# Two fused LoRA layers: order and shape of the first loads, and an uneven split of F

## The chip, the cores and the metric

One Trainium2 chip, one core. The metric is the device time of one launch in microseconds (us), median of several runs; lower is better. TensorE does the matmuls (PE in the profile; PEld is its weight load), VectorE (DVE) and ScalarE (ACT) the elementwise work, GpSimd (POOL) some of it, SyncE (SP) issues transfers.

## The reference

```python
x2 = cond(x)            # x: (8, 128, 512)
#   base = x @ W.T
#   logits = x @ Wr.T + 5 * one_hot(language id); gates = softmax of the top 2 of 8
#   h = x @ A.T (8 experts x rank 16)
#   cond = base + 2 * (h * gates) @ B
out = x + ffn(x2)
#   base = x2 @ W_base.T + b_base
#   gate = softmax(x2 @ W_gate.T); thr = sigmoid(x2 @ W_thr.T + b_thr) / 8
#   weights = max(gate - thr, 0), normalised
#   ffn = base + 2 * ((x2 @ A2.T) * weights) @ B2
```

All of it in float32; the only inputs that are not float32 are the language ids.

## The kernel before, in words

There are 1024 tokens, T = 8 tiles of 128, and every model dimension is 512, cut into K = 4 or Q = 4 slices of 128. The two base layers are folded: x2 is never formed. The kernel first computes F = W^T x M2^T, where M2 has the 138 narrow rows of layer 2 (8 x 16 of A2, 8 gates, 1 threshold, 1 padding; N2 = 138) and the 512 rows of W_base, 650 columns of F in all, with an identity added for the residual x. Then xn = x times the 274 narrow columns of [M1 F] gives layer 1's h and logits and layer 2's share from x (`x_narrow`), G = B1^T x M2^T (`g_mm`) carries layer 1's LoRA part into layer 2, and `out_x` and `out_lora` add up the 512 wide columns of each token tile.

Each float32 operand is split into a rounded float32r part (`_hi`) and the rest (`_lo`), and each product is three matmuls: hi x hi, hi x lo, lo x hi. So W and M2 have to be loaded, cast (W_hi on VectorE, M2T_hi on ScalarE) and subtracted (W_lo and M2T_lo on VectorE, `minus`) before they are read.

The F product contracts over the 512 rows o of W and M2, in slices q = 0 to 3. Its 650 columns are in two parts, `PART`, since a PSUM bank holds 512: 324 and 326 columns, each for k = 0 to 3, in eight banks (`F_BANK`). Per slice TensorE does 24 matmuls (`f_pass`, line 338): 8 of W_hi with M2T_hi, then 16 that mix in M2T_lo and W_lo. The host packs W as [128, 4, 512], so that W[p, q, :] is row q x 128 + p of the matrix, and M2T (650 wide) and B1 (128 wide) alike.

Order around the change: SP issues M2T of slice 0 in its two parts, then W and M2T of slices 1 to 3, then x block 0, M1, x blocks 1 to 3, B1, the ids, the threshold's bias, B2 and the bias. ScalarE issues the two halves of W's slice 0 (`W_HALF`, line 239). TensorE first does WARM_UP = 7 matmuls on a tile of zeros (VectorE's first memset) and 8 matmuls of `shifted_ident` that start the banks of F (`f_identity`, line 345), then the slices. ScalarE casts M2T part by part, then all four blocks of x and M1, and then copies F out of PSUM: part 0 for four k (`f_part(0, k)`), then in turn one k of part 1 and one tile of xn (`xn_copy`). VectorE does W_hi, M2T_lo, W_lo slice by slice, then `x_low(0)`, M1's low part, `x_low(1)`, F_lo of part 0, `x_low(2)`, `x_low(3)`, F_lo of part 1, and the gates. The first `x_narrow` waits for F_lo of its k; `x_narrow(t)` reads block t // 2 of x.

Of the kernel before, what the change touches and what calls it, by code (L numbers as in the profile page):

```python
# [36 lines left out]
MAX_THRESHOLD = 0.125  # L37
MASKED = -3.0e38
EXP_FINITE = 87.0
WARM_UP = 7  # L40


def adaln_ffn_kernel(nc, xT, itok, W, M1T, M2T, B1, B2T, b_base, b_thr, out):
    CHUNKS, _, K, CT = xT.shape
    _, Q, D = W.shape
# [9 lines left out]
    PAIR = 2  # L55
    NX = N1 + N2
    NF = NX + O
    CUT = (N2 + O) // 4 * 2
    PART = [(0, CUT), (CUT, N2 + O)]
    W_HALF = [(0, D // 2), (D // 2, D)]  # L60
    WIDE = max(b - a for a, b in PART)
    assert ER == P and out.shape[0] == T * P

    out_tiles = out.rearrange("(t p) o -> t p o", p=P)

    ctx = ExitStack()
    with ctx:
        def sb(name, shape, dt=F32):
            return ctx.enter_context(nc.sbuf_tensor(name, shape, dt))

        def sem(name):
# [11 lines left out]
        itok_sb = sb("itok_sb", [P, T], I32)  # L83


        zeros = sb("zeros", [P, P], BF16)
        ident = sb("ident", [P, P])
        shifted_ident = sb("shifted_ident", [P, 2 * WIDE + P], BF16)
        xT_hi = sb("xT_hi", [P, K, T * P], F32R)
# [67 lines left out]
        m2_hi, m1_hi, x_hi, f_hi, xn_sc, gn_sc, g_hi, hg_sc, hg_hi, hw_hi, exp1, exp2 = map(sem, (  # L157
            "m2_hi", "m1_hi", "x_hi", "f_hi", "xn_sc", "gn_sc", "g_hi", "hg_sc", "hg_hi", "hw_hi", "exp1", "exp2"))

        zeros_set, w_hi, w_lo, m2_lo, m1_lo, x_lo, f_lo, g_lo, hg_lo, hw_lo = map(sem, (  # L160
            "zeros_set", "w_hi", "w_lo", "m2_lo", "m1_lo", "x_lo", "f_lo", "g_lo", "hg_lo", "hw_lo"))
        gap_set, hg_set, y2_set, shift_set, hw_set, out_set, step_done = map(sem, (
            "gap_set", "hg_set", "y2_set", "shift_set", "hw_set", "out_set", "step_done"))

# [14 lines left out]

        @block.sync  # L180
        def _(sp):
            for i, (a, b) in enumerate(PART):
                sp.dma_start(M2T_sb[:, 0, a:b], M2T[:, 0, a:b]).then_inc(ld_m2_part[i], 16)
            for q in range(1, Q):
                sp.dma_start(W_sb[:, q, :], W[:, q, :]).then_inc(ld_w[q - 1], 16)
                sp.dma_start(M2T_sb[:, q, :], M2T[:, q, :]).then_inc(ld_m2[q - 1], 16)
            sp.dma_start(xT_sb[:, :, chunk_tok(0)], xT[0]).then_inc(ld_x[0], 16)
            sp.dma_start(M1T_sb[:, :, :], M1T).then_inc(ld_m1, 16)
            for c in range(1, CHUNKS):
                sp.dma_start(xT_sb[:, :, chunk_tok(c)], xT[c]).then_inc(ld_x[c], 16)  # L190
            sp.dma_start(B1_sb[:, :, :], B1).then_inc(ld_b1, 16)
            sp.dma_start(itok_sb[:, :], itok.broadcast_to([P, T])).then_inc(ld_itok, 16)
            sp.dma_start(bthr_sb[:, :], b_thr.broadcast_to([P, 1])).then_inc(ld_bthr, 16)
            sp.dma_start(B2T_sb[:, :], B2T).then_inc(ld_b2, 16)
            sp.dma_start(b_sb[:, :], b_base.broadcast_to([P, O])).then_inc(ld_b, 16)

            with sp.Fori(0, T - 2) as t:
                sp.wait_ge(out_set, t + 1)
                sp.dma_start(out_tiles[bass.ds(t, 1)], out_sb[:, bass.ds(t, 1), :]).then_inc(stored, 16)
            sp.wait_ge(out_set, T - 1)  # L200
            sp.dma_start(out_tiles[T - 2], out_sb[:, T - 2, :]).then_inc(stored, 16)
            for h in range(2):
                half = slice(h * HALF, (h + 1) * HALF)
                sp.wait_ge(out_set, T + h)
                sp.dma_start(out_tiles[T - 1, :, half], out_sb[:, T - 1, half]).then_inc(stored, 16)

            sp.wait_ge(stored, 16 * (T + 1))
# [27 lines left out]

        @block.scalar
        def _(act):
            for h, (a, b) in enumerate(W_HALF):
                act.dma_start(W_sb[:, 0, a:b], W[:, 0, a:b]).then_inc(ld_w_half[h], 16)  # L239
            nc.scalar.preload_act_table(ACT.Exp)  # L240

            def copy(dst, src):

                return nc.scalar.copy(dst, src)  # L244

            for q in range(Q):
                for i, (a, b) in enumerate(PART):
                    if q == 0:
                        act.wait_ge(ld_m2_part[i], 16)
                    elif i == 0:  # L250
                        act.wait_ge(ld_m2[q - 1], 16)
                    copy(M2T_hi[:, q, a:b], M2T_sb[:, q, a:b]).then_inc(m2_hi, 1)
            for c in range(CHUNKS):
                act.wait_ge(ld_x[c], 16)
                copy(xT_hi[:, :, chunk_tok(c)], xT_sb[:, :, chunk_tok(c)]).then_inc(x_hi, 1)
                if c == 0:
                    act.wait_ge(ld_m1, 16)
                    copy(F_hi[:, :, 0:N1], M1T_sb[:, :, :]).then_inc(m1_hi, 1)

            def f_part(i, k):  # L260

                a, b = PART[i]
                act.wait_ge(f_mm, i * K + k + 1)
                copy(F_hi[:, k, N1 + a:N1 + b], bank[F_BANK[i][k]][:, 0:b - a]).then_inc(f_hi, 1)

            for k in range(K):
                f_part(0, k)

            def xn_copy(t):

                act.wait_ge(xn_mm, t + 1)
                copy(xn[:, t, :], bank[XN_BANK[t % 2]][:, 0:NX]).then_inc(xn_sc, 1)

            def hgT_copy(g):

                act.wait_ge(hg_T, g + 1)
                copy(hgT[:, group_tok(g)], bank[TR_BANK[g]][:, :]).then_inc(hg_sc, 1)
                copy(hgT_hi[:, group_tok(g)], bank[TR_BANK[g]][:, :]).then_inc(hg_hi, 1)

            def exp_gap(g):  # L280

                act.wait_ge(gap_set, g + 1)
                nc.scalar.activation(egap[:, g * GROUP:(g + 1) * GROUP], gap[:, g * GROUP:(g + 1) * GROUP],
                                     ACT.Exp).then_inc(exp1, 1)

            def exp_shifted(g):

                act.wait_ge(shift_set, 2 * (g + 1))
                nc.scalar.activation(ex[:, g * GROUP:(g + 1) * GROUP, :], shifted[:, g * GROUP:(g + 1) * GROUP, :],
                                     ACT.Exp).then_inc(exp2, 1)  # L290

            def hwT_copy(g):

                act.wait_ge(hw_T, g + 1)
                copy(hwT_hi[:, group_tok(g)], bank[TR_BANK[g]][:, :]).then_inc(hw_hi, 1)

            for t in range(GROUP):
                f_part(1, t)
                xn_copy(t)
            exp_gap(0)  # L300

            act.wait_ge(g_mm, 1)
            copy(G_narrow[:, :], bank[G_BANK[0]][:, 0:N2]).then_inc(gn_sc, 1)
            copy(G_hi[:, 0:CUT - N2], bank[G_BANK[0]][:, N2:CUT]).then_inc(g_hi, 1)
            act.wait_ge(g_mm, 2)
            copy(G_hi[:, CUT - N2:O], bank[G_BANK[1]][:, 0:N2 + O - CUT]).then_inc(g_hi, 1)
            for t in range(GROUP, T):
                xn_copy(t)
            hgT_copy(0)
            exp_gap(1)  # L310
            hgT_copy(1)
            exp_shifted(0)
            hwT_copy(0)
            exp_shifted(1)
            hwT_copy(1)
# [3 lines left out]
        def _(pe):  # L319
# [8 lines left out]

            pe.wait_ge(zeros_set, 1)
            for _ in range(WARM_UP):
                nc.tensor.matmul(bank[0][:, 0:P], zeros[:, :], zeros[:, :], start=True, stop=True)


            def f_pass(q, k, i, W_part, M2T_part, last=False):
# [13 lines left out]
                for k in range(K):  # L350
                    f_identity(k, i)

            for q in range(Q):

                for i in range(2):
                    pe.wait_ge(m2_hi, 2 * q + i + 1)
                    for k in range(K):
                        if i == 0 and q == 0 and k * P in (a for a, _ in W_HALF):
                            pe.wait_ge(w_hi, 1 + k * P * 2 // D)
                        elif i == 0 and k == 0:  # L360
                            pe.wait_ge(w_hi, q + 2)
                        f_pass(q, k, i, W_hi, M2T_hi)
                pe.wait_ge(w_lo, q + 1)
                for i in range(2):
                    pe.wait_ge(m2_lo, 2 * q + i + 1)
                    for k in range(K):
# [134 lines left out]
        def _(dve):  # L501
# [15 lines left out]
            def over_rank(v):  # L517
                return v.unsqueeze(3).broadcast_to([P, v.shape[1], E, R])

            nc.vector.memset(zeros[:, :], 0.0).then_inc(zeros_set, 1)  # L520
            nc.vector.memset(shifted_ident[:, :], 0.0).then_inc(shifted_zero, 1)
            for q in range(Q):
                if q == 0:
                    for h, (a, b) in enumerate(W_HALF):
                        dve.wait_ge(ld_w_half[h], 16)
                        nc.vector.tensor_copy(W_hi[:, 0, a:b], W_sb[:, 0, a:b]).then_inc(w_hi, 1)  # L526
                else:
                    dve.wait_ge(ld_w[q - 1], 16)
                    nc.vector.tensor_copy(W_hi[:, q, :], W_sb[:, q, :]).then_inc(w_hi, 1)
                for i, (a, b) in enumerate(PART):  # L530
                    dve.wait_ge(m2_hi, 2 * q + i + 1)
                    minus(M2T_lo[:, q, a:b], M2T_sb[:, q, a:b], M2T_hi[:, q, a:b]).then_inc(m2_lo, 1)
                    if i == 0:
                        dve.wait_ge(w_hi, q + 2)
                        minus(W_lo[:, q, :], W_sb[:, q, :], W_hi[:, q, :]).then_inc(w_lo, 1)

            def x_low(c):
                dve.wait_ge(x_hi, c + 1)
# [190 lines left out]
```

## Time and profile before

| | |
|---|---|
| median of 3 runs | 77.58 us (77.48 to 77.68) |
| the profiled execution | 77.65 us |
| its span, first to last instruction | 75.9 us |
| TensorE busy | 71.1 us (94% of the span), 425 matmuls |
| VectorE, ScalarE, GpSimd busy | 42.7, 20.0, 6.0 us |
| read from and written to HBM | 5.55 MB, 2.10 MB |

The profile has one execution. Its page gives busy times and the chain of work that ended last; the trace behind it can be asked for single instructions, for the DMA rate in fine slices and for windows of the span. A wait is named by what ended it ("[1.12 <-DMA M2T_sb]" is 1.12 us of idle time that a transfer ended). Instructions of one engine overlap a little at their ends, and matmuls are pipelined: the cost of one in a row of many is the distance between starts and not its duration.

### The profile page before, as it was taken

What the parts mean: (1) busy time and instruction counts of PE and PEld (TensorE: products, weight loads), DVE (VectorE), ACT (ScalarE), POOL (GpSimd) and SP (SyncE); (2) the same over time, 40 slices, a digit from 0 to 9 for tenths busy, and PEclk for the clock granted to TensorE, in tenths of its full rate; (3) what the DMA queues carried; (4) which work ended last, traced back from release to release, by engine and by line L of the source; (5) the groups of instructions that cost most, each with busy time, mean ns of one, the idle gap of its engine ahead of it and who ended that gap; (6) DMA issues with size and microseconds to landing.
All of it is one profiled execution on the core that took longest, in us unless ns stands there. A gap on an engine that the chain in (4) does not pass through costs nothing.

```text
span 75.9 us, 1148 instructions
## 1 busy us (share of the span) xinstructions
PE 71.1 (94%) x425; PEld 63.4 (84%) x425; DVE 42.7 (56%) x122; ACT 20.0 (26%) x43; POOL 6.0 (8%) x13
## 2 busy tenths in 40 slices
PE   4958999999999999999999999999999999999960
PEld 3518999999999999999888889888888878998850
DVE  2029889870899868900689838919726030303460
ACT  1541356677833414222710060030011000000000
POOL 2400000002993000000000000000000000000000
PEclk9999999999999999999999999999999999999999
DMA  0899999998000000000000000000022302030364
GB/s 6 217 286 289 394 389 365 348 349 285 6 0 0 0 0 0 4 0 9 0 0 0 0 0 0 0 0 0 0 76 71 138 28 110 0 138 0 138 247 167
DMA packets 5716, 7.70 MB, mean 102 GB/s; under 512 B 720, under 2 KB 3536, under 8 KB 5712
## 3 DMA queue, kind: packets, MB, share of 16 engines
q1 hardware_dynamic: 5424, 7.38, 29.1%
q10 hardware_dynamic: 288, 0.26, 1.1%
q8 instruction: 3, 0.05, 0.3%
q14 instruction: 1, 0.01, 0.0%
HBM read 5.55 MB, written 2.10 MB: 101 GB/s over the span
## 4 chain that ended last, share of the span: by engine, by line
PE 89%; DMA 6%; DVE 1%; ACTq 1%; issue 0%
PE bank L323 65%; PE bank L338 19%; DMA W_sb<-in_W_dram 6%; PE bank L423 2%; PE bank L393 2%; DVE xT_sb L677 1%; ACTq L239 1%; DVE W_hi L526 0%
## 5 line engine op out<-in xcount | busy, mean ns | idle before, releaser
L323 PE MATMUL bank<-F_hi,xT_hi 128*128 128x274 f32 (+2 forms) x68 | 23.1, 339 | 0.0
L323 PE MATMUL bank<-F_hi,xT_lo 128*128 128x274 f32 (+2 forms) x68 | 22.6, 332 | 0.0
L323 PE MATMUL bank<-F_lo,xT_hi 128*128 128x274 f32 (+2 forms) x68 | 22.6, 332 | 0.0
L323 PEld LDWEIGHTS bank<-F_hi,xT_lo 128*128 128x128 f32 x68 | 12.8, 189 | 1.2
L323 PEld LDWEIGHTS bank<-F_lo,xT_hi 128*128 128x128 f32 x68 | 12.9, 189 | 1.0
L323 PEld LDWEIGHTS bank<-F_hi,xT_hi 128*128 128x128 f32 x68 | 12.8, 189 | 1.0
L651 DVE TENSOR_TENSOR xT_sb<-bank,b_sb 128x512 f32<-128x512 f32 x7 | 4.8, 690 | 10.9 <-PE bank L323 10.9
L338 PE MATMUL bank<-M2T_lo,W_hi 128*128 128x324 f32 (+1 forms) x32 | 9.7, 314 | 0.0
L338 PE MATMUL bank<-M2T_hi,W_lo 128*128 128x324 f32 (+1 forms) x32 | 9.6, 312 | 0.0
L338 PE MATMUL bank<-M2T_hi,W_hi 128*128 128x324 f32 (+1 forms) x32 | 5.8, 317 | 1.1 <-DVE W_hi L526 1.1
L338 PEld LDWEIGHTS bank<-M2T_hi,W_hi 128*128 128x128 f32 x32 | 4.9, 188 | 1.9 <-ACT M2T_hi L244 1.0
L512 DVE TENSOR_TENSOR xT_lo<-xT_sb,xT_hi 128x1024 fp32r<-128x1024 f32 x4 | 6.0, 1531 | 0.7 <-ACT xT_hi L244 0.7
L338 PEld LDWEIGHTS bank<-M2T_lo,W_hi 128*128 128x128 f32 x32 | 6.0, 188 | 0.1
L338 PEld LDWEIGHTS bank<-M2T_hi,W_lo 128*128 128x128 f32 x32 | 6.0, 188 | 0.0
L244 ACT COPY xn<-bank 128x274 f32<-128x274 f32 x8 | 3.1, 389 | 8.3 <-PE bank L323 8.3
L244 ACT CAST M2T_hi<-M2T_sb 128x324 fp32r<-128x324 f32 (+1 forms) x8 | 3.4, 463 | 5.6 <-DMA M2T_sb<-in_M2T_dram 5.6
L244 ACT CAST xT_hi<-xT_sb 128x1024 fp32r<-128x1024 f32 x4 | 4.2, 1050 | 2.1 <-DMA xT_sb<-in_xT_dram 2.1
L512 DVE TENSOR_TENSOR F_lo<-bank,F_hi 128x324 fp32r<-128x324 f32 (+1 forms) x8 | 3.5, 488 | 2.1 <-ACT F_hi L244 2.1
L512 DVE TENSOR_TENSOR M2T_lo<-M2T_sb,M2T_hi 128x324 fp32r<-128x324 f32 (+1 forms) x8 | 4.0, 494 | 0.6 <-ACT M2T_hi L244 0.6
L244 ACT CAST hwT_hi<-bank 128x512 fp32r<-128x512 f32 x2 | 1.2, 586 | 11.0 <-PE bank L393 11.0
L323 PE MATMUL bank<-G_lo,hgT_hi 128*128 128x512 f32 (+1 forms) x9 | 3.3, 369 | 0.0
L323 PE MATMUL bank<-G_hi,hgT_hi 128*128 128x512 f32 (+1 forms) x9 | 3.3, 368 | 0.0
(95 smaller groups left out, 91.6 us busy)
## 6 DMA issues: line engine op xcount, KB each, us to landing
xT_sb<-in_xT_dram SPq DMA_DIRECT2D x4, 512.0 KB, 8.9
out_dram<-xT_sb SPq DMA_DIRECT2D x7, 256.0 KB, 2.0
M2T_sb<-in_M2T_dram SPq DMA_DIRECT2D x3, 325.0 KB, 6.5
W_sb<-in_W_dram SPq DMA_DIRECT2D x3, 256.0 KB, 6.1
M1T_sb<-in_M1T_dram SPq DMA_DIRECT2D x1, 272.0 KB, 7.7
W_sb<-in_W_dram ACTq DMA_DIRECT2D x2, 128.0 KB, 4.0
B_sb<-in_B_dram SPq DMA_DIRECT2D x1, 256.0 KB, 8.6
B2T_sb<-in_B2T_dram SPq DMA_DIRECT2D x1, 256.0 KB, 6.6
```

The costliest lines, as they stand in the source:

```text
L239: act.dma_start(W_sb[:, 0, a:b], W[:, 0, a:b]).then_inc(ld_w_half[h], 16)
L244: return nc.scalar.copy(dst, src)
L323: mm = nc.tensor.matmul(dst, lhsT, rhs, start=first and n == 0, stop=last and n == len(terms) - 1)
L338: return nc.tensor.matmul(bank[F_BANK[i][k]][:, 0:b - a], W_part[:, q, k * P:(k + 1) * P], M2T_part[:, q, a:b], start=False, stop=last)
L393: last = nc.tensor.transpose(bank[TR_BANK[g]][:, i * P:(i + 1) * P], h[:, g * GROUP + i, :], ident[:, :])
L423: last = nc.tensor.matmul(bank[Y2_BANK[j % 2]][:, i * N2:(i + 1) * N2], hgT[:, tok(PAIR * j + i)], G_narrow[:, :], start=True, stop=True)
L512: return nc.vector.tensor_tensor(lo, whole, hi.bitcast(F32), ALU.subtract)
L651: nc.vector.tensor_tensor(out_sb[:, t, :], bank[OUT_BANK[t % RING]][:, :], b_sb[:, :], ALU.add).then_inc(out_set, 1)
L677: nc.vector.tensor_tensor(out_sb[:, T - 1, half], bank[HALF_BANK[h]][:, 0:HALF], b_sb[:, half], ALU.add).then_inc(out_set, 1)
```

## The change

- The row (p, q) of W, M2T and B1 in memory is no longer taken as partition p of slice q. The memory is read as 512 rows one behind the other, and slice q is rows q x 128 to q x 128 + 127, side by side. A slice of W is then one piece of 256 KB instead of 128 rows 8 KB apart, one of M2T 325 KB instead of rows 10.4 KB apart. The contraction over o takes its 512 rows in another order, the same one in all three operands. B1's tile has four pieces of 512 B for each partition, where it had one of 2 KB.
- F's parts are 240 and 410 columns instead of 324 and 326. G, cut at the same place, too.
- All loads are issued by SP: M2T part 0, W's two halves, M2T part 1, then as before.
- TensorE's slice 0 goes by what has arrived: part 0 with the first half of W, with the second half, then part 1. VectorE's W_lo of slice 0 is two halves.
- ScalarE casts x block 2 behind F's part 0 and x block 3 behind xn(1).
- WARM_UP is 10, on the constant 1.0 that the program sets up anyway; the tile of zeros is gone.

SP's first issues, before and then in the change (names as in the code; the numbers are partitions x elements of the tile):

```order
L183 DMA M2T_sb<-in_M2T_dram 128x324
L183 DMA M2T_sb<-in_M2T_dram 128x326
L185 DMA W_sb<-in_W_dram 128x512
L186 DMA M2T_sb<-in_M2T_dram 128x650
L185 DMA W_sb<-in_W_dram 128x512
```

```order
L187 DMA M2T_sb<-in_M2T_dram 128x240
L191 DMA W_sb<-in_W_dram 128x256 x2
L187 DMA M2T_sb<-in_M2T_dram 128x410
L194 DMA W_sb<-in_W_dram 128x512
L195 DMA M2T_sb<-in_M2T_dram 128x650
L194 DMA W_sb<-in_W_dram 128x512
```

The two halves of W came from ScalarE and stand now between M2T's parts, so each load behind them is issued two places later on SP.

TensorE's slice 0, before (from its first real matmul) and then in the change:

```order
L338 MATMUL bank<-M2T_hi,W_hi 128x324 [waits w_hi,m2_hi]
L338 MATMUL bank<-M2T_hi,W_hi 128x324
L338 MATMUL bank<-M2T_hi,W_hi 128x324 [waits w_hi]
L338 MATMUL bank<-M2T_hi,W_hi 128x324
L338 MATMUL bank<-M2T_hi,W_hi 128x326 [waits m2_hi]
L338 MATMUL bank<-M2T_hi,W_hi 128x326 x3
L338 MATMUL bank<-M2T_lo,W_hi 128x324 [waits m2_lo,w_lo]
L338 MATMUL bank<-M2T_hi,W_lo 128x324
```

```order
L350 MATMUL bank<-M2T_hi,W_hi 128x240 [waits w_hi,m2_hi]
L350 MATMUL bank<-M2T_hi,W_hi 128x240
L350 MATMUL bank<-M2T_lo,W_hi 128x240 [waits m2_lo]
L350 MATMUL bank<-M2T_lo,W_hi 128x240
L350 MATMUL bank<-M2T_hi,W_lo 128x240 [waits w_lo]
L350 MATMUL bank<-M2T_hi,W_lo 128x240
L350 MATMUL bank<-M2T_hi,W_hi 128x240 [waits w_hi,m2_hi]
L350 MATMUL bank<-M2T_hi,W_hi 128x240
L350 MATMUL bank<-M2T_lo,W_hi 128x240 [waits m2_lo]
L350 MATMUL bank<-M2T_lo,W_hi 128x240
```

Six matmuls need only the first half of W and the narrow part of M2T; before it was two.

ScalarE around the F copies, in the change (before, all four casts of x stood ahead of the four of F's part 0):

```order
L251 CAST xT_hi<-xT_sb 128x4x256 [waits ld_x1]
L251 CAST F_hi<-bank 128x240 [waits f_mm] x4
L251 CAST xT_hi<-xT_sb 128x4x256 [waits ld_x2]
L251 CAST F_hi<-bank 128x410 [waits f_mm]
L251 COPY xn<-bank 128x274 [waits xn_mm]
L251 CAST F_hi<-bank 128x410 [waits f_mm]
L251 COPY xn<-bank 128x274 [waits xn_mm]
L251 CAST xT_hi<-xT_sb 128x4x256 [waits ld_x3]
```

Blocks 2 and 3 of x now stand behind work that waits for TensorE.

```diff
 EXP_FINITE = 87.0
-WARM_UP = 7
+WARM_UP = 10
+NARROW_PART = 240
...
     NF = NX + O
-    CUT = (N2 + O) // 4 * 2
+    CUT = max(NARROW_PART, N2)
     PART = [(0, CUT), (CUT, N2 + O)]
...
     out_tiles = out.rearrange("(t p) o -> t p o", p=P)
+    W_rows = W.rearrange("p q d -> (p q) d").rearrange("(q p) d -> q p d", p=P)
+    M2T_rows = M2T.rearrange("p q n -> (p q) n").rearrange("(q p) n -> q p n", p=P)
+    B1_rows = B1.rearrange("p q e -> (p q) e").rearrange("(q p) e -> p q e", p=P)
...
-        zeros = sb("zeros", [P, P], BF16)
         ident = sb("ident", [P, P])
...
-        zeros_set, w_hi, w_lo, m2_lo, m1_lo, x_lo, f_lo, g_lo, hg_lo, hw_lo = map(sem, (
-            "zeros_set", "w_hi", "w_lo", "m2_lo", "m1_lo", "x_lo", "f_lo", "g_lo", "hg_lo", "hw_lo"))
+        w_hi, w_lo, m2_lo, m1_lo, x_lo, f_lo, g_lo, hg_lo, hw_lo = map(sem, (
+            "w_hi", "w_lo", "m2_lo", "m1_lo", "x_lo", "f_lo", "g_lo", "hg_lo", "hw_lo"))
         gap_set, hg_set, y2_set, shift_set, hw_set, out_set, step_done = map(sem, (
...
         def _(sp):
-            for i, (a, b) in enumerate(PART):
-                sp.dma_start(M2T_sb[:, 0, a:b], M2T[:, 0, a:b]).then_inc(ld_m2_part[i], 16)
+            def load_m2_part(i):
+                a, b = PART[i]
+                sp.dma_start(M2T_sb[:, 0, a:b], M2T_rows[0, :, a:b]).then_inc(ld_m2_part[i], 16)
+
+            load_m2_part(0)
+            for h, (a, b) in enumerate(W_HALF):
+                sp.dma_start(W_sb[:, 0, a:b], W_rows[0, :, a:b]).then_inc(ld_w_half[h], 16)
+            load_m2_part(1)
             for q in range(1, Q):
-                sp.dma_start(W_sb[:, q, :], W[:, q, :]).then_inc(ld_w[q - 1], 16)
-                sp.dma_start(M2T_sb[:, q, :], M2T[:, q, :]).then_inc(ld_m2[q - 1], 16)
+                sp.dma_start(W_sb[:, q, :], W_rows[q]).then_inc(ld_w[q - 1], 16)
+                sp.dma_start(M2T_sb[:, q, :], M2T_rows[q]).then_inc(ld_m2[q - 1], 16)
             sp.dma_start(xT_sb[:, :, chunk_tok(0)], xT[0]).then_inc(ld_x[0], 16)
...
                 sp.dma_start(xT_sb[:, :, chunk_tok(c)], xT[c]).then_inc(ld_x[c], 16)
-            sp.dma_start(B1_sb[:, :, :], B1).then_inc(ld_b1, 16)
+            sp.dma_start(B1_sb[:, :, :], B1_rows).then_inc(ld_b1, 16)
             sp.dma_start(itok_sb[:, :], itok.broadcast_to([P, T])).then_inc(ld_itok, 16)
...
         def _(act):
-            for h, (a, b) in enumerate(W_HALF):
-                act.dma_start(W_sb[:, 0, a:b], W[:, 0, a:b]).then_inc(ld_w_half[h], 16)
             nc.scalar.preload_act_table(ACT.Exp)
...
                     copy(M2T_hi[:, q, a:b], M2T_sb[:, q, a:b]).then_inc(m2_hi, 1)
-            for c in range(CHUNKS):
+            def x_high(c):
                 act.wait_ge(ld_x[c], 16)
                 copy(xT_hi[:, :, chunk_tok(c)], xT_sb[:, :, chunk_tok(c)]).then_inc(x_hi, 1)
-                if c == 0:
-                    act.wait_ge(ld_m1, 16)
-                    copy(F_hi[:, :, 0:N1], M1T_sb[:, :, :]).then_inc(m1_hi, 1)
+
+            x_high(0)
+            act.wait_ge(ld_m1, 16)
+            copy(F_hi[:, :, 0:N1], M1T_sb[:, :, :]).then_inc(m1_hi, 1)
+            x_high(1)
...
                 f_part(0, k)
+            x_high(2)
...
                 xn_copy(t)
+                if t == 1:
+                    x_high(3)
             exp_gap(0)
...
-            pe.wait_ge(zeros_set, 1)
+            ones = nc.const_aps.tensor(1.0, [P, P], BF16)
             for _ in range(WARM_UP):
-                nc.tensor.matmul(bank[0][:, 0:P], zeros[:, :], zeros[:, :], start=True, stop=True)
+                nc.tensor.matmul(bank[0][:, 0:P], ones, ones, start=True, stop=True)
...
-            for q in range(Q):
-
+            for h in range(2):
+                ks = range(h * K // 2, (h + 1) * K // 2)
+                pe.wait_ge(m2_hi, 1)
+                pe.wait_ge(w_hi, h + 1)
+                for k in ks:
+                    f_pass(0, k, 0, W_hi, M2T_hi)
+                pe.wait_ge(m2_lo, 1)
+                for k in ks:
+                    f_pass(0, k, 0, W_hi, M2T_lo)
+                pe.wait_ge(w_lo, h + 1)
+                for k in ks:
+                    f_pass(0, k, 0, W_lo, M2T_hi)
+            pe.wait_ge(m2_hi, 2)
+            for k in range(K):
+                f_pass(0, k, 1, W_hi, M2T_hi)
+                f_pass(0, k, 1, W_lo, M2T_hi)
+            pe.wait_ge(m2_lo, 2)
+            for k in range(K):
+                f_pass(0, k, 1, W_hi, M2T_lo)
+
+            for q in range(1, Q):
+
+                pe.wait_ge(w_hi, q + 2)
                 for i in range(2):
...
                     for k in range(K):
-                        if i == 0 and q == 0 and k * P in (a for a, _ in W_HALF):
-                            pe.wait_ge(w_hi, 1 + k * P * 2 // D)
-                        elif i == 0 and k == 0:
-                            pe.wait_ge(w_hi, q + 2)
                         f_pass(q, k, i, W_hi, M2T_hi)
-                pe.wait_ge(w_lo, q + 1)
+                pe.wait_ge(w_lo, q + 2)
                 for i in range(2):
...
-            nc.vector.memset(zeros[:, :], 0.0).then_inc(zeros_set, 1)
             nc.vector.memset(shifted_ident[:, :], 0.0).then_inc(shifted_zero, 1)
-            for q in range(Q):
-                if q == 0:
-                    for h, (a, b) in enumerate(W_HALF):
-                        dve.wait_ge(ld_w_half[h], 16)
-                        nc.vector.tensor_copy(W_hi[:, 0, a:b], W_sb[:, 0, a:b]).then_inc(w_hi, 1)
-                else:
-                    dve.wait_ge(ld_w[q - 1], 16)
-                    nc.vector.tensor_copy(W_hi[:, q, :], W_sb[:, q, :]).then_inc(w_hi, 1)
-                for i, (a, b) in enumerate(PART):
-                    dve.wait_ge(m2_hi, 2 * q + i + 1)
-                    minus(M2T_lo[:, q, a:b], M2T_sb[:, q, a:b], M2T_hi[:, q, a:b]).then_inc(m2_lo, 1)
-                    if i == 0:
-                        dve.wait_ge(w_hi, q + 2)
-                        minus(W_lo[:, q, :], W_sb[:, q, :], W_hi[:, q, :]).then_inc(w_lo, 1)
+            def m2_low(q, i):
+                a, b = PART[i]
+                dve.wait_ge(m2_hi, 2 * q + i + 1)
+                minus(M2T_lo[:, q, a:b], M2T_sb[:, q, a:b], M2T_hi[:, q, a:b]).then_inc(m2_lo, 1)
+
+            for h, (a, b) in enumerate(W_HALF):
+                dve.wait_ge(ld_w_half[h], 16)
+                nc.vector.tensor_copy(W_hi[:, 0, a:b], W_sb[:, 0, a:b]).then_inc(w_hi, 1)
+                if h == 0:
+                    m2_low(0, 0)
+                dve.wait_ge(w_hi, h + 1)
+                minus(W_lo[:, 0, a:b], W_sb[:, 0, a:b], W_hi[:, 0, a:b]).then_inc(w_lo, 1)
+            m2_low(0, 1)
+            for q in range(1, Q):
+                dve.wait_ge(ld_w[q - 1], 16)
+                nc.vector.tensor_copy(W_hi[:, q, :], W_sb[:, q, :]).then_inc(w_hi, 1)
+                m2_low(q, 0)
+                dve.wait_ge(w_hi, q + 2)
+                minus(W_lo[:, q, :], W_sb[:, q, :], W_hi[:, q, :]).then_inc(w_lo, 1)
+                m2_low(q, 1)
...
```

## Rows read from the trace of the kernel before

**Rows 1.** The page: busy time of each engine, share of the span, instructions.

```profile
PE 71.1 (94%) x425; PEld 63.4 (84%) x425; DVE 42.7 (56%) x122; ACT 20.0 (26%) x43; POOL 6.0 (8%) x13
```

**Rows 2.** The chain that ended last, in order of time: start us, us, what.

```profile
1.15 4.41 DMA W_sb<-in_W_dram
...
5.59 0.30 DVE W_hi L526
...
5.93 14.41 PE bank L338 x94
...
39.39 0.94 PE bank L423 x8
40.33 2.79 PE bank L323 x12
```

**Rows 3.** Timeline, first 8 us: start us, us, engine, line, op, [idle <-releaser].

```profile
0.74 0.88 SPq L183 DMA_DIRECT2D M2T_sb<-in_M2T_dram  x2
...
4.06 0.46 ACT L244 CAST M2T_hi<-M2T_sb 128x324 fp32r<-128x324 f32 x1 [1.12 <-DMA M2T_sb<-in_M2T_dram]
...
4.26 0.30 DVE L526 CAST W_hi<-W_sb 128x256 fp32r<-128x256 f32 x1 [2.90 <-DMA W_sb<-in_W_dram]
...
4.70 0.53 PE L338 MATMUL bank<-M2T_hi,W_hi 128*128 128x324 f32 x2 [0.41 <-DVE W_hi L526]
...
5.80 0.49 DVE L512 TENSOR_TENSOR M2T_lo<-M2T_sb,M2T_hi 128x324 fp32r<-128x324 f32 x1
...
6.20 0.68 DVE L512 TENSOR_TENSOR W_lo<-W_sb,W_hi 128x512 fp32r<-128x512 f32 x1
...
7.44 0.83 ACT L244 CAST M2T_hi<-M2T_sb 128x324 fp32r<-128x324 f32 x2 [1.60 <-DMA M2T_sb<-in_M2T_dram]
```

**Rows 4.** Timeline, TensorE's identity matmuls.

```profile
1.95 2.35 PE L345 MATMUL bank<-shifted_ident 128*128 128x324 bf16 x8
```

**Rows 5.** Windows A:B: length, busy (instructions) by engine, granted clock, DMA share, GB/s.

```profile
0.90:1.95 1.05, 0.93 (x8) 0.67 (x8) 0.42 (x2) 0.29 (x1) 0.35 (x2) 1.00 0.26 18
1.95:4.30 2.35, 2.34 (x8) 1.03 (x8) 0.04 (x1) 1.23 (x2) 0.79 (x4) 1.00 0.84 218
...
6.94:9.43 2.49, 2.49 (x18) 2.49 (x17) 2.19 (x6) 0.83 (x2) 0.00 (x0) 1.00 1.02 374
```

**Rows 6.** Timeline, TensorE: end of F, first x_narrow, and 256-column matmuls.

```profile
17.80 0.31 PE L338 MATMUL bank<-M2T_lo,W_hi 128*128 128x324 f32 x1
...
20.03 0.31 PE L338 MATMUL bank<-M2T_hi,W_lo 128*128 128x326 f32 x1
20.18 0.29 PE L323 MATMUL bank<-F_hi,xT_hi 128*128 128x274 f32 x1
...
65.74 0.28 PE L323 MATMUL bank<-F_hi,xT_hi 128*128 128x256 f32 x1
...
67.42 0.28 PE L323 MATMUL bank<-F_hi,xT_lo 128*128 128x256 f32 x1
```

**Rows 7.** DMA rate in 40 slices, 1.9 to 5.9 and 18 to 20; the last load.

```profile
GB/s 124 96 132 132 229 106 80 83 57 132 225 348 400 377 403 352 316 308 211 182 210 235 239 219 358 326 259 372 323 339 337 375 268 268 305 264 363 307 275 228
...
GB/s 287 328 656 205 410 205 287 246 205 328 164 205 164 123 123 41 123 41 82 82 41 41 41 0 41 0 41 0 0 0 0 0 0 0 0 0 0 0 0 0
...
b_sb<-in_b_base_dram SPq DMA_DIRECT2D x1, 256.0 KB, 6.7
```

**Rows 8.** Timeline: x blocks 1 to 3, issue, cast and subtraction.

```profile
6.33 3.55 SPq L190 DMA_DIRECT2D xT_sb<-in_xT_dram  x3
...
14.84 1.05 ACT L244 CAST xT_hi<-xT_sb 128x1024 fp32r<-128x1024 f32 x1 [0.65 <-DMA xT_sb<-in_xT_dram]
...
15.92 1.23 DVE L512 TENSOR_TENSOR xT_lo<-xT_sb,xT_hi 128x1024 fp32r<-128x1024 f32 x1 [0.38 <-ACT xT_hi L244]
...
20.82 3.59 DVE L512 TENSOR_TENSOR xT_lo<-xT_sb,xT_hi 128x1024 fp32r<-128x1024 f32 x2
```

**Rows 9.** Timeline, GpSimd: B1's low part.

```profile
19.24 1.30 POOL L233 TENSOR_TENSOR B_lo<-B_sb,B_hi 128x512 fp32r<-128x512 f32 x1
```

## The prediction

> **What bounds the kernel now.** The page first. TensorE has work for 71.1 us of a 75.9 us span [rows 1]: hardly any idle time is left to remove except at the start. The chain of waits says where. It runs through a load of half a slice of W (issued at 1.15, landed 4.41 us later, at 5.56), the cast of that half on VectorE, and from 5.93 through TensorE alone: 94 matmuls of the F product in 14.41 us, then x times F and so on to the last sum [rows 2]. So a change to the program helps only if it (a) brings the end of the F product forward or (b) shortens the matmuls behind it, and it hurts if it opens a hole in them. 0.3% (0.23 us) is about what a measurement of this kernel can tell from no change.
>
> The timeline of the first 8 us shows what the F product waits for [rows 3]. ScalarE starts its cast of the first part of M2 at 4.06, when the load has landed; VectorE casts the first half of W at 4.26; TensorE starts 2 matmuls at 4.70, and then nothing until the second half of W has been cast (5.59 + 0.29). The clock is not the limit there: the 8 identity matmuls before took 2.35 us, some 0.29 each for 324 columns, near the 0.27 of 1.2 GHz [rows 4], while the windows list the granted clock as 1.00 even there [rows 5]; the steady F matmuls come every (20.03 - 17.80) / 15 = 0.149 us [rows 6], which is 2.4 GHz, and so do those behind 5.93 (14.41 / 94 = 0.153).
>
> **The matmuls.** Before, 24 matmuls per slice, 12 of 324 and 12 of 326 columns: 24 x 0.149 = 3.57 us. Now 12 of 240 and 12 of 410. Spacing for 256 columns is (67.42 - 65.74) / 14 = 0.120 us [rows 6]; the slope to 325 columns is (0.149 - 0.120) / 69 = 0.42 ns a column, so 240 columns take 0.113. The 12 matmuls of 512 columns take 2.79, or 0.2325 each [rows 2]; interpolating, 410 columns take 0.186. A pair is 0.299 against 0.298: no change, 3.59 us per slice. Is there a floor under narrow matmuls? The 138-column group in the chain comes at 0.94 / 8 = 0.1175 [rows 2]. That bounds the loss: 48 narrow matmuls of F and 12 of G by up to 0.004, and with the 0.120 of 256 columns as a floor by 0.007: 0 to 0.4 us. I take 0, since 240 is much nearer to 256, which lies on the slope.
>
> **The loads.** Before, M2's first part (SP) and W's first half (ACT) start at 0.74 and interleave with the two others, so none is ready early. Now they go in the order of need on one queue: M2 first part (960 B x 128 = 123 kB), W halves (131 kB each), M2 second part (210 kB). How fast do bytes arrive? The fine slices of the DMA rate from 1.9 on are 0.1 us each [rows 7]: 252 kB by 3.3, and 19 kB before 1.95 [rows 5]. The first 254 kB have thus moved by 3.25, and all 595 kB of slice 0 by 4.46 (252 + 268 to 4.3, then 358 and 326 GB/s). From the last byte to the landing: the last load is issued at 13.11 and lands 6.7 later, at 19.81, while its packets end at about 19.3 (slices of 0.05 us) [rows 7]: 0.5 us. If the rate stays, W's first half is there at L0 = 3.8 (4.24 before) and M2's second part at Lm = 5.0 (5.38 before, and W's second half at 5.56). Slice 1 is complete after the same bytes in the same order, so its M2 lands at 7.43 as before (the cast at 7.44 waits for it [rows 3]). The identities (2600 columns, as before) start at 1.95 [rows 4] and wait for VectorE's memset of shifted_ident and POOL's select: one memset less and a longer one cancel, three more warm-up matmuls fill that wait: nothing. They are through at 4.1, ahead of L0 + 0.31.
>
> **Three chains to the end of F**, with VectorE's subtractions at 0.49 for 324 and 0.68 for 512 columns [rows 3] (so 240: 0.41, 256: 0.42, 410: 0.58), each starting some 0.09 before the last one ends (5.80 + 0.49 against 6.20), and casts of 256 columns at 0.30:
> 1. From L0: cast done at L0 + 0.31, M2_lo at + 0.63, W_lo at + 0.96; TensorE runs two matmuls behind each and has done six at + 1.23. The second half's cast ends at + 1.17, its W_lo at + 1.50, so six more are done at + 1.91. Then 12 x 0.186 and three slices of 3.59: L0 + 1.91 + 2.23 + 10.77 = L0 + 14.9 = 18.7.
> 2. From Lm: ScalarE's cast of 410 columns (0.46 for 324 [rows 3], some 0.53) and a hand-over, 0.6; + 2.23 + 10.77 = Lm + 13.6 = 18.6.
> 3. From slice 1's M2 at 7.43: a cast of 240 columns (0.4) and hand-over, then three slices: 7.43 + 0.47 + 10.77 = 18.67.
> The latest is 18.7; F ended at 20.18 (the first matmul of x times F). One more 0.1 for groups that start late (of the 14.41 us before, 94 x 0.149 = 14.0 are matmuls): the F product ends at 18.8, **1.4 us earlier**.
>
> **What could be late next.** x times F needs F_lo, and VectorE does x_low(1) ahead of it: the second block of x lands at 14.83, its cast runs at 14.84, the subtraction at 15.92 for 1.23 [rows 8], so F_lo(0) is there at 17.06 + 0.40 and the first matmul at 17.5 at the earliest; the others follow every 0.32 while TensorE needs one in 0.38. 18.8 is above it. ScalarE's casts of x blocks 2 and 3 go behind F's first part and behind xn(1): the x_lo blocks are read by token tiles 4 and 6, behind the G product, 9 us and more after 18.8; VectorE needs 2 x 1.23, or the 3.59 that they took beside POOL [rows 8]. xn(2) and F's second part wait up to 1.05 us for the cast of block 3, and are read by tile 4 and by out_x(0), over 4 us later. B1 in pieces of 512 B instead of 2 KB may land up to 1 us late; POOL is done with it at 19.24 + 1.30 = 20.5 [rows 9], and TensorE asks at 24.9 instead of 26.3. SP issues two more loads ahead of the rest (0.88 / 2 = 0.44 us each [rows 3]), but the later ones are held back by the DMA engines (three x issues take 3.55 us, busy share 1.02 behind 6.94 [rows 5, 8]): nothing. G_hi, of 102 and 410 columns, has VectorE's gates before it. Everything later is anchored to TensorE and moves with it. Sum: 77.65 (span 75.9 and 1.75 around it) - 1.4 = 76.25; the median of 77.58 is 0.07 lower, so **76.2 us**.
>
> **Issue against packets.** The rows say that the two queues gained nothing: both first loads were issued at 0.74 and landed 3.3 and 3.5 later. The Trainium skill ("DMA: Bandwidth & Descriptors", Issuing engines are not separate DMA queues) has the same, and that several issuers save the sequencer's issue time; this speaks against the change, which gives that time up. By it W's first half would be 0.44 later than its bytes allow, L0 = 4.2 and the end of F 19.1, a time of 76.6 instead of 76.2.
>
> **Rivals.**
> A. The forecast: three chains near 18.7. Own range 75.8 to 76.7. Chance 0.60.
> B. One queue starts slower: loads are issued at 0.74, 1.18, 1.62 and 2.06, and the first microsecond moves only 57 to 229 GB/s [rows 7]. At worst L0 is 4.24 + 0.44 = 4.68 and F ends at 19.6: 77.0 to 77.1. Against it: data starts 1 us behind the issue, so there is a load in hand. 0.17.
> C. The rows side by side load faster. The rate was 218 GB/s between 1.95 and 4.30, and 374 between 6.94 and 9.43 [rows 5]. At 374 from 1.8 the 254 kB land at 3.0 and slice 1 (1.19 MB) at 5.5; then x_low(1) is the wall, 17.5 to 18.1: 75.0 to 75.6. Against it: the later slices, 8 and 10 KB apart as well, did reach 374. 0.14.
> D. Slower: the new order of rows loads worse, and the second block of x is late. F_lo needs x_low(1), at 2.7 us behind the landing, so the point is 20.18 - 2.7 = 17.5, against 14.83 now. The 2.95 MB between 6.94 and 14.83 would have to come 28% slower (3.1 us): F's first use at 20.6, 78.1 us. For it only that the layout is new and that the DMA engines are full. 0.04.
> E. The start is bound by something else: L0 at 5.3 (20.18 - 14.9) would give no change, 77.6; it takes loads 1.5 us later than worked out. 0.05, of it 0.03 within 0.3%.
>
> **The numbers.** Faster by over 0.3%: A, B, C and the rest of E, 0.93; within: 0.03; slower: D, 0.04. The range reaches to the bound of B and into C: 75.3 to 77.0.
>
> **What would show it.** Right: VectorE's first cast of W at 3.6 to 4.0, ScalarE's 410-column cast near 5.0, slice 1 starting on TensorE at 7.8 to 8.2, the first matmul of x times F at 18.5 to 19.0, and from there the same 53 us to the end. Narrow and wide matmuls spaced 0.113 and 0.186. Wrong: a first cast behind 4.3, a hole in TensorE between 8 and the end, x_low(1) ending behind 18.4, or a spacing of 0.12 for 240 columns.

## The result, and the profile after

| | before | the change |
|---|---|---|
| executions compared | 20 | 20 |
| median | 78.97 us | 76.65 us |
| lowest, highest | 77.48, 79.53 | 75.96, 77.42 |
| the profiled execution (its span) | 77.65 us (75.9) | 76.21 us (74.4) |
| first matmul of x times F | 20.18 [rows 6] | 18.78 |

The ratio of the two kernels is 0.986 (95% interval 0.983 to 0.989): 1.1 us faster, where 1.4 was forecast. The ratio compares only the executions within 1.5% of the fastest of their kernel: 14 of the 20 of before, all at 78.8 or above, are left out, and 4 of the change (77.34 to 77.42); over all executions the medians lie 2.3 us apart. Why both numbers differ from 1.4 is the main finding below.

The chain that ended last, in the change (start us, us, what):

```profile
0.78 1.23 PE bank L345 x10
2.01 2.29 PE bank L357 x8
4.30 14.64 PE bank L350 x96
18.94 15.84 PE bank L335 x120
```

No transfer is left in it. Before, it began with 4.41 us of a load [rows 2]; now TensorE is its own bound from 0.78 on. The timeline of the same execution shows the start:

```profile
2.85 0.39 ACT L251 CAST M2T_hi<-M2T_sb 128x240 fp32r<-128x240 f32 x1 [0.83 <-DMA M2T_sb<-in_M2T_dram]
...
3.38 0.29 DVE L557 CAST W_hi<-W_sb 128x256 fp32r<-128x256 f32 x1 [2.02 <-DMA W_sb<-in_W_dram]
...
3.83 0.89 PE L350 MATMUL bank<-M2T_hi,W_hi 128*128 128x240 f32 x2
...
4.51 0.46 PE L350 MATMUL bank<-M2T_lo,W_hi 128*128 128x240 f32 x2
4.62 0.54 ACT L251 CAST M2T_hi<-M2T_sb 128x410 fp32r<-128x410 f32 x1 [1.38 <-DMA M2T_sb<-in_M2T_dram]
...
4.81 0.39 PE L350 MATMUL bank<-M2T_hi,W_lo 128*128 128x240 f32 x2
...
7.40 0.83 ACT L251 CAST M2T_hi<-M2T_sb 128x240 fp32r<-128x240 f32 x2 [2.24 <-DMA M2T_sb<-in_M2T_dram]
...
7.94 1.25 PE L350 MATMUL bank<-M2T_hi,W_hi 128*128 128x240 f32 x7
```

The first cast of W is at 3.38 (4.26 before [rows 3]), slice 1's M2T still at 7.40 (7.44 before). The first two real matmuls stand behind the identities. Two of 240 columns take 0.43 us at 1.2 GHz (change_again, below) and the next pair starts at 4.51, so by this estimate TensorE was free at about 4.1. The pair at 4.51 still takes 0.30, from 4.81 on a pair takes 0.22: the clock rose near 4.6. The end of F:

```profile
16.83 0.28 PE L350 MATMUL bank<-M2T_lo,W_hi 128*128 128x240 f32 x1
...
17.17 0.28 PE L350 MATMUL bank<-M2T_hi,W_lo 128*128 128x240 f32 x1
17.28 0.35 PE L350 MATMUL bank<-M2T_lo,W_hi 128*128 128x410 f32 x1
...
18.59 0.35 PE L350 MATMUL bank<-M2T_hi,W_lo 128*128 128x410 f32 x1
18.78 0.29 PE L335 MATMUL bank<-F_hi,xT_hi 128*128 128x274 f32 x1
```

(17.17 - 16.83) / 3 = 0.113 us for 240 columns, (18.59 - 17.28) / 7 = 0.187 for 410, as interpolated.

### The profile page after: what moved, and what is told of

Read it like the earlier page. It is cut to its first block, busy times and chain, and to the rows that moved or that the text cites. A ratio compares the mean times of both kernels' runs of the same rounds, so it can differ in the third digit from the quotient of the medians.

```text
span 74.4 us, 1154 instructions
## 1 busy us (share of the span) xinstructions
PE 71.0 (95%) x428; PEld 64.1 (86%) x428; DVE 42.6 (57%) x122; ACT 19.7 (27%) x43; POOL 6.1 (8%) x13
## 4 chain that ended last, share of the span: by engine, by line
PE 95%; DVE 1%; issue 0%
PE bank L335 66%; PE bank L350 20%; PE bank L357 3%; PE bank L452 3%; PE bank L422 2%; PE bank L345 2%; DVE xT_sb L711 1%
## 5 line engine op out<-in xcount | busy, mean ns | idle before, releaser
L350 PE MATMUL bank<-M2T_hi,W_lo 128*128 128x240 f32 (+1 forms) x32 | 9.2, 311 | 0.0
L350 PE MATMUL bank<-M2T_lo,W_hi 128*128 128x240 f32 (+1 forms) x32 | 8.6, 314 | 0.0
L350 PE MATMUL bank<-M2T_hi,W_hi 128*128 128x240 f32 (+1 forms) x32 | 6.8, 331 | 0.0
L541 DVE TENSOR_TENSOR M2T_lo<-M2T_sb,M2T_hi 128x240 fp32r<-128x240 f32 (+1 forms) x8 | 3.9, 493 | 1.9 <-ACT M2T_hi L251 1.9
L251 ACT CAST M2T_hi<-M2T_sb 128x240 fp32r<-128x240 f32 (+1 forms) x8 | 3.4, 463 | 5.7 <-DMA M2T_sb<-in_M2T_dram 5.7
L541 DVE TENSOR_TENSOR F_lo<-bank,F_hi 128x240 fp32r<-128x240 f32 (+1 forms) x8 | 3.4, 488 | 0.8 <-ACT F_hi L251 0.8
L251 ACT CAST F_hi<-bank 128x240 fp32r<-128x240 f32 (+1 forms) x8 | 3.2, 447 | 1.7 <-PE bank L350 1.7
```

The source lines that it names most:

```text
L350: return nc.tensor.matmul(bank[F_BANK[i][k]][:, 0:b - a], W_part[:, q, k * P:(k + 1) * P], M2T_part[:, q, a:b], start=False, stop=last)
L541: return nc.vector.tensor_tensor(lo, whole, hi.bitcast(F32), ALU.subtract)
```

## Experiments

Medians are of all executions, ratios are formed as above. There are three series, on three chips, each with the kernel before beside it (medians 78.72, 78.70, 78.50). The first has far_rows, two_queues, even_parts and warm7, the second before_rows, warm0, before_warm10 and change_again, the third less_ident, before_fill and change_third. The first has no run of the change beside it, so its kernels are compared with the change through their ratios to before.

| kernel | executions | range | median | ratio to before (95%) |
|---|---|---|---|---|
| change_again | 12 | 76.45 to 77.43 | 77.08 | 0.989 (0.984 to 0.995) |
| change_third | 6 | 76.33 to 77.12 | 76.94 | 0.988 (0.983 to 0.993) |
| far_rows | 12 | 76.45 to 78.70 | 76.96 | 0.991 (0.988 to 0.995) |
| before_rows | 12 | 76.58 to 77.61 | 77.06 | 0.992 (0.988 to 0.997) |
| two_queues | 6 | 76.33 to 77.16 | 76.44 | 0.988 (0.983 to 0.992) |
| even_parts | 6 | 76.09 to 76.78 | 76.51 | 0.985 (0.981 to 0.989) |
| warm7 | 12 | 76.26 to 77.43 | 77.07 | 0.991 (0.986 to 0.995) |
| warm0 | 12 | 76.67 to 77.62 | 77.35 | 0.995 (0.991 to 0.999) |
| less_ident | 6 | 76.68 to 77.24 | 76.86 | 0.989 (0.985 to 0.994) |
| before_warm10 | 12 | 77.35 to 79.45 | 77.88 | 0.999 (0.994 to 1.004) |
| before_fill | 12 | 77.45 to 78.95 | 78.19 | 1.004 (0.999 to 1.009) |

### Which part brings the loads in sooner

**far_rows**: the change without its rows side by side.

```diff
-    W_rows = W.rearrange("p q d -> (p q) d").rearrange("(q p) d -> q p d", p=P)
+    W_rows = W.rearrange("p q d -> q p d")
```

(M2T likewise; B1 as before.)

> The change with slices of W, M2T and B1 as before, in rows 8 and 10 KB apart (and B1 in 2 KB pieces); all else is the change. Theory 1 (the gain is the order of need on one queue): VectorE's first cast of W starts at 3.4 to 3.9, the first matmul of x times F at 18.8 to 19.0, time within 0.2 us of the change. Rival (the gain is the rows side by side): first cast behind 4.1, F ends behind 19.5, 0.8 us or more slower than the change.

**before_rows**: the three `_rows` views in the kernel before, nothing else.

> The kernel before with slices of W, M2T and B1 taken from rows side by side, nothing else of the change. Theory (rows side by side get the first loads in sooner): VectorE's first cast of W starts before 4.0 instead of 4.26 and the second before 5.3 instead of 5.59, 0.2 to 0.5 us faster. Rival (only order and queue matter): 4.2 and 5.6, same time within 0.1 us.

**two_queues**: the change, with `act.dma_start(W_sb[:, 0, a:b], W_rows[0, :, a:b])` on ScalarE again.

> The change with the two halves of W's slice 0 issued by ScalarE again, all else is the change. Theory 1: M2T's two parts and W's halves share the DMA engines again, W's first half lands near 4.0 instead of 3.4, and the first matmul of x times F comes 0.1 to 0.4 us later than in the change. Rival (the queue does not matter, TensorE's identity matmuls up to 4.2 and slice 1's M2T at 7.4 hide it): within 0.1 us of the change.

Timelines of far_rows and then of before_rows:

```profile
2.86 0.39 ACT L251 CAST M2T_hi<-M2T_sb 128x240 fp32r<-128x240 f32 x1 [0.84 <-DMA M2T_sb<-in_M2T_dram]
...
4.41 0.29 DVE L557 CAST W_hi<-W_sb 128x256 fp32r<-128x256 f32 x1 [3.04 <-DMA W_sb<-in_W_dram]
```

```profile
3.64 0.29 DVE L530 CAST W_hi<-W_sb 128x256 fp32r<-128x256 f32 x1 [2.29 <-DMA W_sb<-in_W_dram]
...
4.08 2.54 PE L342 MATMUL bank<-M2T_hi,W_hi 128*128 128x324 f32 x8
...
4.60 0.30 DVE L530 CAST W_hi<-W_sb 128x256 fp32r<-128x256 f32 x1 [0.67 <-DMA W_sb<-in_W_dram]
```

With rows far apart, the order of need brings in M2T's first part at 2.86 and W's first half not before 4.41 (4.26 before the change). With rows side by side alone and both queues, W's halves are cast at 3.64 and 4.60, 0.6 and 1.0 us sooner than before; in two_queues at 3.51 and 4.77. The other profiles agree: the first cast of W is at 4.22 to 4.61 in the seven with rows far apart, and at 3.38 to 3.64 in eight of the nine with rows side by side (4.02 in warm0). So it is the rows, not the one queue, that bring the first half of W in sooner.

By the ratios neither half of the change stands out in time: far_rows gains 0.7 us and before_rows 0.6, and the change 0.8 to 1.1 in its three series; the intervals overlap, so whether the two halves add up is not shown. far_rows came out as the rival had it for the load (4.41); its time is 0.2 to 0.4 us above the change's by the ratios, between the two expectations. Its profile is of its slowest execution (78.70 us, F ends at 21.27), so the end of F says nothing of the other eleven. before_rows gained slightly more than the 0.2 to 0.5 expected. two_queues is as its rival had it: not slower than the change.

What the ratio leaves out separates them better. 56 of 94 executions of the kernel before, here and in the result, took 78.5 us or more, and 1 of 12 of far_rows. Of the 92 executions of the seven kernels with rows side by side none did, and of these 12 are before_rows (beside it, 20 of 35 of before). So the rows alone are enough to make the executions near 79 us go away, and alone they take 1.6 us off the median (78.70 to 77.06), as much as the change beside them (77.08).

### The narrow part, the warm-up and the identities

**even_parts** sets `NARROW_PART = 324`; **warm7** `WARM_UP = 7`; **warm0** `WARM_UP = 0`; **less_ident** drops three identity matmuls that write only zeros:

```diff
                 for k in range(K):
-                    f_identity(k, i)
+                    if i == 1 or k == 0:
+                        f_identity(k, i)
```

(and `start=k > 0` in the first `f_pass` of the narrow part).

> The change with F's parts at 324 and 326 columns. If 240-column matmuls cost what the slope says (0.113 us, measured 0.111 in the change), the 96 matmuls take as long in either split and only the start differs: 0 to 0.2 us slower. If the narrow part is what fills the wait for the second half, 0.3 us or more slower.

> The change with 7 warm-up matmuls instead of 10, starting at 0.8 as in the change. If they only fill a wait: no difference. If TensorE's clock rises later because it was idle between 1.5 and 1.9, the matmuls behind 4.3 run at 1.2 GHz for longer: 0.3 to 1.7 us slower in some or all executions.

> The change without warm-up matmuls: TensorE starts at 1.9 with the identity matmuls. Theory 2: the clock rises later, the matmuls from 4.3 on run spaced 0.21 us for 240 columns and not 0.11 for some microseconds more, and the median is 1.0 to 1.8 us above the change. Rival (the warm-up does nothing): as the change.

> The change without the three identity matmuls that only write zeros (narrow part, k = 1 to 3); the first real matmul into these banks starts them. The identities end near 3.5 instead of 4.1, the first real matmul starts at 3.7 when W's first half is cast. If TensorE's own work at 1.2 GHz is the bound: F ends 0.2 to 0.4 us earlier where the clock rises at the same time. If slice 1's M2T (7.4 to 7.9) is the bound: no difference.

even_parts is as fast as the change: the narrow split is worth nothing that these runs can tell. warm7 has a ratio of 0.991, with an interval that overlaps the change's. warm0 is 0.3 us slower than change_again beside it (77.35 against 77.08), far less than the 1.0 to 1.8 expected, and in its one profile W also came late (first cast at 4.02). less_ident hardly gains (76.86 against 76.94 beside it), but it tested little. TensorE and what it waited for in its profile:

```profile
3.90 0.76 PE L350 MATMUL bank<-M2T_hi,W_hi 128*128 128x240 f32 x2 [0.19 <-DVE W_hi L558]
4.45 0.63 PE L350 MATMUL bank<-M2T_lo,W_hi 128*128 128x240 f32 x2
...
5.82 0.54 ACT L251 CAST M2T_hi<-M2T_sb 128x410 fp32r<-128x410 f32 x1 [2.52 <-DMA M2T_sb<-in_M2T_dram]
```

The second pair starts at 4.45, only 0.07 sooner than in change_again, since with the identities gone TensorE waits for W's cast instead; and in this execution M2T's wide part was late as well (5.82 against 4.62 to 5.32), so its F ended at 19.54.

### When TensorE's clock rises

**change_again** and **change_third** are the change, unedited; **before_look1** to **before_look3** the kernel before, one profile each; **before_warm10** is before with `WARM_UP = 10`; **before_fill** is before with matmuls of zeros, that add 0, in TensorE's holes:

```diff
+            fill(4)
             for q in range(Q):
...
                         if i == 0 and q == 0 and k * P in (a for a, _ in W_HALF):
+                            if k:
+                                fill(7)
                             pe.wait_ge(w_hi, 1 + k * P * 2 // D)
```

> The change once more, beside the others on the same chip. Theory 2: executions between 76.0 and 77.4; the first matmul of x times F comes at 18.8 where the clock rises by 4.6, and 0.5 us later for each microsecond that it rises later.

> The change, beside the two others on the same chip: median 76.6 to 77.1, none above 77.6.

> The kernel before with 10 warm-up matmuls instead of 7, which fill TensorE's idle time between 1.7 and 1.95. Theory 2 (times of one kernel differ by the moment at which TensorE's clock rises from 1.2 to 2.4 GHz, and this comes earlier where TensorE has been busy without holes): executions near 79 us get rarer, the fastest stay at 77.5. Rival (the spread has another cause): the same two groups at 77.5 and 79 as before.

> The kernel before, its loads untouched, with 4 matmuls of zeros (adding 0 to bank 0) behind the identities and 7 ahead of the wait for W's second half, so that TensorE has hardly a hole between 1.9 and 5.9. Theory 2 (the executions near 79 us are those in which TensorE's clock rises late, because of these holes): the group near 79 is gone or rare, and the median falls from 78.7 to 77.5 to 78.0, with no load landing sooner. Rival (the spread comes from the loads): two groups as before and a median of 78.5 or more.

> The kernel before once more, one profile. Theory 2: where the execution takes 78.5 us or more, the matmuls behind TensorE's first holes (from 4.7 or 5.9 on) are spaced 0.28 us instead of 0.149 for some 2 to 4 us, and F ends at 21 to 22 instead of 20.2. Rival: the matmuls are as fast, and a load lands 1 us or more later.

> The kernel before, a second look for an execution near 79 us: by theory 2 it has matmuls spaced 0.28 us behind 5.9 (F ends at 21 to 22), by the rival a late load.

> The kernel before, a third look for an execution near 79 us: by theory 2 it has matmuls spaced 0.28 us behind 5.9 (F ends at 21 to 22), by the rival a late load.

TensorE in change_again, an execution of 77.21 us:

```profile
3.92 0.80 PE L350 MATMUL bank<-M2T_hi,W_hi 128*128 128x240 f32 x2
4.52 0.63 PE L350 MATMUL bank<-M2T_lo,W_hi 128*128 128x240 f32 x2
4.94 0.63 PE L350 MATMUL bank<-M2T_hi,W_lo 128*128 128x240 f32 x2
...
6.22 0.63 PE L350 MATMUL bank<-M2T_hi,W_lo 128*128 128x240 f32 x2
6.65 0.46 PE L350 MATMUL bank<-M2T_hi,W_hi 128*128 128x410 f32 x1
6.95 0.35 PE L350 MATMUL bank<-M2T_hi,W_lo 128*128 128x410 f32 x1
```

A pair of 240-column matmuls takes 0.43 us (4.94 - 4.52), 0.21 each, which is 1.2 GHz; the change in spacing comes at 6.8. In the first profile of the same kernel it came near 4.6 (two in 0.39 from 4.81). The loads were as early in both (first cast of W at 3.48 and 3.38). F ended at 19.77 against 18.78. 2.2 us more at half speed should cost 1.1; it cost 1.0. Not all of that is due to the clock alone: slice 1's M2T was cast at 7.90 here. TensorE starts slice 1 some 0.54 behind that cast where the load is the bound (8.26 and 8.80 in change_third, below), so even with an early rise it would have started it at 8.4 and not at 7.94; it did at 9.01. Some 0.6 us are the clock's, and the load would have cost most of the rest by itself.

The kernel before, look 3 (79.27 us), and its chain of waits beside that of look 1 (77.44 us):

```profile
4.66 2.95 PE L338 MATMUL bank<-M2T_hi,W_hi 128*128 128x324 f32 x8 [0.37 <-DVE W_hi L526]
...
7.67 0.47 PE L338 MATMUL bank<-M2T_hi,W_lo 128*128 128x324 f32 x1
7.95 0.47 PE L338 MATMUL bank<-M2T_lo,W_hi 128*128 128x324 f32 x1
...
9.84 0.47 PE L338 MATMUL bank<-M2T_hi,W_lo 128*128 128x326 f32 x1
10.11 0.35 PE L338 MATMUL bank<-M2T_lo,W_hi 128*128 128x326 f32 x1
10.29 0.32 PE L338 MATMUL bank<-M2T_hi,W_lo 128*128 128x326 f32 x1
```

```profile
5.61 16.35 PE bank L338 x94
```

```profile
5.73 14.41 PE bank L338 x94
```

In look 3 matmuls of 324 columns come every 0.27 us until 10.1, then every 0.15 to 0.18, and F ended at 21.80, within the expected 21 to 22. No load was late; the second half of W was cast at 5.27, before look 1's 5.38. The same 94 matmuls take 1.94 us more, and the whole execution 1.83. So in this execution near 79 us the excess is the clock's, and far_rows' profile (78.70 us) shows the same with a rise at 9.0. That the others near 79 us have the same cause is likely and not shown. In look 1, look 2 and the first profile of before (77.44 to 77.68 us) the clock was up before the last wait for W ended, and the time at 1.2 GHz cost nothing.

before_fill supports this only in part. Three of its 12 executions are at 78.5 or above, against 9 of 17 of the kernel before beside it; but the rest moved up, and the median fell by 0.3 only, to 78.19, where 77.5 to 78.0 was expected. before_warm10 has 4 of 12 above 78.5, against 20 of 35 beside it, too few to tell. What lets the clock rise late was not isolated. In the two profiles where it rose at 9.0 or later (look 3 and far_rows) TensorE had been idle just before its first real matmul; in every profile with rows side by side that idle time is 0.19 us or none, and the clock was up by 7.2. But the idle time is not enough by itself. Look 1 has the same as look 3, and a rise before 5.73:

```profile
4.70 0.88 PE L338 MATMUL bank<-M2T_hi,W_hi 128*128 128x324 f32 x2 [0.41 <-DVE W_hi L526]
5.73 1.16 PE L338 MATMUL bank<-M2T_hi,W_hi 128*128 128x324 f32 x6 [0.15 <-DVE W_hi L526]
```

change_third (77.09 us) shows the other bound. Its clock was up at 4.2 (0.23 us to the next pair), earlier than in the two others, yet F ended at 19.64. TensorE, ScalarE's cast, TensorE behind it, and the same stretch in the chain that ended last:

```profile
4.22 0.39 PE L350 MATMUL bank<-M2T_lo,W_hi 128*128 128x240 f32 x2
4.45 0.48 PE L350 MATMUL bank<-M2T_hi,W_lo 128*128 128x240 f32 x2
```

```profile
8.26 0.83 ACT L251 CAST M2T_hi<-M2T_sb 128x240 fp32r<-128x240 f32 x2 [2.41 <-DMA M2T_sb<-in_M2T_dram]
```

```profile
8.80 0.89 PE L350 MATMUL bank<-M2T_hi,W_hi 128*128 128x240 f32 x5 [0.39 <-ACT M2T_hi L251]
```

```profile
3.07 5.17 DMA M2T_sb<-in_M2T_dram
8.24 0.02 issue
8.26 0.40 ACT M2T_hi L251
8.66 0.14 issue
8.80 11.01 PE bank L350 x72
```

Slice 1's M2T was cast at 7.40, 7.90 and 8.26 in three profiles of one kernel. The last opens a hole of 0.39 us. It is issued at 3.07 in all three, behind W's two halves, and at 2.13 before. Over all profiles the cast starts at 7.28 to 8.48 (median 7.9) in the eight profiles where SP issues everything, and at 6.82 to 7.58 (median 7.3) in the eight where ScalarE issues W's halves. That the issue order is the cause is not shown: the one profile with the rest of the change and W's halves on ScalarE, two_queues, has 7.58.

## Why the prediction was right or wrong

- **"The clock is not the limit there"** is the step that failed. For the kernel before, in the profile at hand, it held. I carried it over to the change, costing all 96 matmuls of F at 0.113 and 0.186, those of 2.4 GHz. But the wait for W had covered the time until the clock rose, and the change takes that cover away: TensorE is free for its first real matmul at 4.1, the clock rises between 4.2 and 6.8, and each microsecond in between costs half of one. The row for it was there: 8 identities at 0.29 us each up to 4.3, one row ahead of the first real matmul [rows 4].
- **The time before.** 77.58 was the median of three executions. Of the 20 in the result six are near it and 14 at 78.8 or above, and the median is 78.97. The forecast has no term for them, so the 2.3 us between the medians are not its gain: look 3 shows 1.9 us lost to a rise at 10.1, and the step that called the clock no limit had left this out, too.
- **The first profile agrees by luck.** Chain 1 put the twelve narrow matmuls of slice 0 at an end of 5.71, slice 1 at 7.94 and F's end, with 0.1 more, at 18.8; the trace has 5.71, 7.94 and 18.78. But the load was 0.4 sooner than L0, and this was lost again because TensorE was not free before 4.1 and ran its first pairs at 1.2 GHz. Two errors cancel. The two other profiles of the change, of 77.21 and 77.09 us, have a late clock and a late load respectively. So 1.4 us is the gain of one of the shortest executions (76.21 us); by the ratios it is 1.1 here and 0.8 and 0.9 in the two later series.
- **L0.** Forecast 3.8 "in the order of need on one queue"; the cast came at 3.38. The order does not bring it (4.41 in far_rows), the rows side by side do (3.64 in before_rows). That was rival C's cause, at 0.14; but its time did not follow, because TensorE was not free earlier and slice 1 did not land earlier. "They are through at 4.1, ahead of L0 + 0.31" was therefore wrong as well: 3.38 + 0.29 = 3.67 lies ahead of 4.1.
- **Lm.** Forecast 5.0; the cast starts at 4.62, 4.92 and 5.32.
- **Slice 1's M2T.** Forecast 7.43; cast at 7.40, 7.90, 8.26. One profile could not give its spread, which is worth up to 0.8 us in chain 3. The two loads that SP issues ahead of it were put at "nothing"; 7.9 against 7.3 in the medians of eight profiles each speaks against that, without proving it.
- **Matmul widths.** 0.113 and 0.187 measured for 0.113 and 0.186 (the rows interpolate to 0.187: 0.149 and 85 columns at 0.45 ns each); no floor at 240 columns.
- **What could be late next.** Nothing was: from the first matmul of x times F to the last sum it took 53.0 us in the change (18.78 to 71.81) and 53.1 before; x_low(1) started at 15.14, F_lo at 17.19.
- **Issue against packets.** With one issue more ahead of it W would have been there at 4.2 and the time 76.6. The cast came at 3.38, so for W's first half the issues on SP cost nothing that showed; for slice 1's M2T it is open. The Trainium skill ("DMA: Bandwidth & Descriptors", Issuing engines are not separate DMA queues) says that transfers run on the same DMA engines whichever engine issues them; two_queues agrees, whose ratio 0.988 is within the change's 0.986 to 0.989.
- **Rivals.** B (a slow start of one queue), D and E did not happen. The change is faster, as given 0.93. The range from 75.3 to 77.0 holds the median, 76.65, and 76.5 that the ratio gives on the 77.58 of the first three executions; the medians of the two later series, 77.08 and 76.94, lie at its upper edge.

## What to carry to other kernels

A wait at the start of a kernel may be hiding a TensorE that still runs at half clock. When loads are brought forward into it, cost the first matmuls by the spacing of the row just ahead of them, and not by that of the steady state. Two remedies for one wait need not add up when each alone reaches the next bound: here rows side by side alone gave some 0.6 us and everything else alone 0.7, where both together gave 0.8 to 1.1, though the intervals do not rule out a plain sum. And one profile shows one draw: look at several executions before a start-up effect of 1 us is taken as a constant.

## What the runs showed of the hardware

- The rise from 1.2 to 2.4 GHz came at 4.2, 4.6 and 6.8 us after the start in three executions of one unchanged program, and at 10.1 in one of the kernel before, with the granted clock listed as 1.00 (so from 4.66 to 10.10 in look 3); only the spacing of matmuls shows it. The Trainium skill ("TensorE: Matmul & The Clock Gate", Part 1: The HAM clock gate) says that the number of matmuls at the low clock differs from run to run of one kernel; these executions agree, and here it costs up to 1.9 us of 77.
- Loads of 128 rows of 1 KB from rows 2 KB apart were ready 0.6 us sooner than from rows 8 KB apart (before_rows: 3.64 against 4.26), both with the same order and queues, M2T's rows having moved together as well. The seven profiles with rows far apart have 4.22 to 4.61, the nine with rows side by side 3.38 to 4.02. Why was not found.
